# A four-layer adaptive transformer block on one core: dense mixture with rows asked a block ahead, weight loads spread, gate logits as 512-column products and four up-products early

## What was changed

Five things change, all of them in the dense mixture and its preparation.

1. SP handles, for j = 0 to 7: gates j stored and asked back, then pair j+2 (after the turn of pair j), then, from j = 1, three of the later layers' weight loads. The last load, `wo2`, stands behind the loop.
2. The logits are products with 17 router columns as weights, and the block's 512 columns stream: two products on HT and two on the squares, into bank 7 as 17 rows. ScalarE copies these to `gate_logitT` (`logits_copy`), and TensorE turns them back in four small transposes into bank 6 (`turn_logits`). `rsq` is zero but for its last column, which is one.
3. TensorE's up-products 0 to 3 of block 0 (`mixture_up`), with ScalarE's four hidden units, stand in the preparation of blocks 0 and 1: the first between the logits of block 0 and their turn, the others behind that turn.
4. Steps move within a block: logits stay at f = 4, `logits_copy` at 5, `turn_logits` and `scores` at 6, and root, choice, exponential and gates all at 7.
5. `condrow`, `cent`, `cent_sq`, `route` and `gate_logitT` share one buffer of 17 partitions by 1024 columns (`row_ops`).

SP:

```diff
-            store_gates(0)
-            load_gates(0)
-            store_gates(1)
-            load_gates(1)
-            for g, name in enumerate(("wf", "wi", "wc", "wo", "uf", "ui", "uc", "uo")):
-                sp.dma_start(uraw[:, g], t["L2_ffn_" + name].rearrange("(k p) m -> p k m", p=P)).then_inc(uraw_loaded, 16)
...
-            for j in range(2, NTILE):
-
-                sp.wait_ge(crow_psum, NTILE + j - 1)
-                load_pair(1, j)
+            def load_later(n):
+                for dst, name, order, loaded in later[3 * n:3 * n + 3]:
+                    sp.dma_start(dst, t[name].rearrange(order, p=P)).then_inc(loaded, 16)
+
+            for j in range(NTILE):
+
                 store_gates(j)
                 load_gates(j)
+                if j + 2 < NTILE:
+
+                    sp.wait_ge(crow_psum, NTILE + j + 1)
+                    load_pair(1, j + 2)
+                if j:
+                    load_later(j - 1)
+            sp.dma_start(wo2, t["L2_cond_Wo"]).then_inc(w2_loaded, 16)
```

ScalarE and VectorE:

```diff
+            def logits_copy(j):
+                act.wait_ge(logit_psum, NTILE + NTILE + j + 1)
+                if j:
+
+                    act.wait_ge(logit_turned, NTILE + j)
+                nc.scalar.copy(gate_logitT, banks[7][0:RL]).then_inc(logitT_ready, 1)
...
             square(0)
+            logits_copy(0)
             norm_sqrt(0)
             gate_exp(0)
             gates_copy(0)
+            for f in range(RING):
+                mixture_hidden(0, f)
             square(1)
+            logits_copy(1)
...
-                        if f == 6:
+                        if f == 5:
+                            logits_copy(j + 2)
+                        if f == 7:
                             norm_sqrt(j + 2)
-                        if f == 7:
                             gate_exp(j + 2)
...
-                        if f == 5:
+                        if f == 6:
                             scores(j + 2)
-                        if f == 6:
+                        if f == 7:
                             choose2(j + 2)
-                        if f == 7:
                             gates(j + 2)
```

TensorE (`ffn_tile` goes, and its loop stands in the mixture with the new steps):

```diff
             def logits2(j):
                 pe.wait_ge(x_added, NTILE + j + 1)
...
+                for k in range(KD):
+                    nc.tensor.matmul(banks[7][0:RL], rw[:, 2, k], HT[:, k, cols(j)], start=k == 0, stop=False)
+                pe.wait_ge(sq_ready, j + 1)
+                for k in range(KD):
+                    last = nc.tensor.matmul(banks[7][0:RL], rsq[:, k], sq[:, k], start=False, stop=k == KD - 1)
+                last.then_inc(logit_psum, 1)
+
+            def turn_logits(j):
+                pe.wait_ge(logitT_ready, NTILE + j + 1)
                 for s in range(NSUB):
...
+                    last = nc.tensor.transpose(banks[6][:, s * RL:(s + 1) * RL], gate_logitT[:, s * P:(s + 1) * P], ident[0:RL, 0:RL])
+                last.then_inc(logit_turned, 1)
...
+            def mixture_up(j, f):
+
+                pe.wait_ge(S["hid_ready"], j * E + f + 1)
+                for k in range(KD):
+                    last = nc.tensor.matmul(banks[f % RING][:], v1[:, f, k], HT[:, k, cols(j)], start=k == 0, stop=k == KD - 1)
+                last.then_inc(S["up_psum"], 1)
+
             turn_pair(1, 0)
             logits2(0)
+            pe.wait_ge(w1f_loaded, 2 * 16)
+            mixture_up(0, 0)
+            turn_logits(0)
+            for f in range(1, RING):
+                mixture_up(0, f)
             turn_gates(0)
             turn_pair(1, 1)
             logits2(1)
...
+            turn_logits(1)
             for j in range(NTILE):
...
+                    if f == 6 and j + 2 < NTILE:
+                        turn_logits(j + 2)
```

More of the change, by code:

```diff
@@ L80, in build_program @@
         ones = sb("ones", [P, P])
-        condrow = sb("condrow", [B, D])
+        RL = 17
+        row_ops = sb("row_ops", [RL, 4 * D])
+        condrow = row_ops[0:B, 0:D]
         condT = sb("condT", [P, KD, B])
@@ L165, in build_program @@
         rprod = sb("rprod", [P, KD, B, E])
-        cent = sb("cent", [E, D])
-        cent_sq = sb("cent_sq", [E, D])
+        cent, cent_sq, route = (row_ops[0:E, i * D:(i + 1) * D] for i in (1, 2, 3))
+        gate_logitT = row_ops[:, 0:TILE]
         cent_n = sb("cent_n", [E, 4])
-        route = sb("route", [E, D])
         wsh1 = WB[:, 8192:9216].rearrange("p (k f) -> p k f", k=KD)
@@ L823, in gates_copy, with mixture_hidden @@
                 nc.scalar.copy(gT[:, j % 2], banks[6][0:NSUB * E, 0:P]).then_inc(gT_ready, 1)
+            def mixture_hidden(j, f):
+                hidden(ffn[2], f % RING, j * E + f, ACT.Gelu, v1b[:, f:f + 1], "act_hid")
             square(0)
+            logits_copy(0)
             norm_sqrt(0)
@@ L833, in _ @@
                 for f in range(E):
-                    hidden(ffn[2], f % RING, j * E + f, ACT.Gelu, v1b[:, f:f + 1], "act_hid")
+                    if j or f >= RING:
+                        mixture_hidden(j, f)
                     if f == 1 and j + 1 < NTILE:
@@ L1059, in _ @@
             tile_table(r_inc[0:1, :, NBLK - 1:NBLK])
-            link(V.tensor_tensor(cent_sq[:], cent[:], cent[:], ALU.mult))
-            link(V.tensor_reduce(cent_n[:, 0:1], cent_sq[:], AX_X, ALU.add))
+            link(V.tensor_tensor(cent_sq, cent, cent, ALU.mult))
+            link(V.tensor_reduce(cent_n[:, 0:1], cent_sq, AX_X, ALU.add))
             V.tensor_copy(cent_n[:, 2:3], cent_n[:, 0:1]).then_inc(cent_sum, 1)
@@ L1585, in logits0 @@
                         last.then_inc(logit_turned, 1)
[L1587 to L1608, removed]
-                                                    start=h == 0 and not out_extra, stop=h == n - 1)
-                        last.then_inc(S["hid_used"], 1)
             half_of = lambda m: slice(m * P, (m + 1) * P)
@@ L1692, in turn_pair @@
                 if l == 1 and j:
+                    pe.wait_ge(gT_ready, j)
                     pe.wait_ge(norm_sum, j)
-                    pe.wait_ge(gT_ready, j)
                 for k in range(KD):
@@ L1819, in logits2 @@
                 pe.wait_ge(x_added, NTILE + j + 1)
-                for s in range(NSUB):
-                    o = banks[7][:, s * RL:s * RL + 2 * E]
-                    for k in range(KD):
-                        nc.tensor.matmul(o, HT[:, k, bass.ds(j * TILE + s * P, P)], rw[:, 2, k, 0:2 * E],
-                                         start=s == 0 and k == 0, stop=k == KD - 1, skip_group_check=True)
-                pe.wait_ge(sq_ready, j + 1)
-                for s in range(NSUB):
-                    for k in range(KD):
-                        last = nc.tensor.matmul(banks[7][:, s * RL + 2 * E:(s + 1) * RL], sq[:, k, s * P:(s + 1) * P], ones[:, 0:1],
-                                                start=False, stop=k == KD - 1, skip_group_check=True)
-                last.then_inc(logit_psum, 1)
+                for k in range(KD):
[6 more added lines that the diff above has]
+                pe.wait_ge(logitT_ready, NTILE + j + 1)
+                for s in range(NSUB):
+                    last = nc.tensor.transpose(banks[6][:, s * RL:(s + 1) * RL], gate_logitT[:, s * P:(s + 1) * P], ident[0:RL, 0:RL])
+                last.then_inc(logit_turned, 1)
             def turn_gates(j):
@@ L1858, in gate_work @@
                         logits2(j + 2)
-                ffn_tile(S, E, lambda k: HT[:, k, cols(j)], lambda f, k: v1[:, f, k], lambda h, m: v2[:, h, half_of(m)], j,
-                         bias_sum, gate_work)
+                    if f == 6 and j + 2 < NTILE:
+                        turn_logits(j + 2)
+                for f in range(E + LAG):
+                    if f < E:
+                        if j or f >= RING:
+                            mixture_up(j, f)
+                        gate_work(f)
+                    h = f - LAG
+                    if h == 0:
+                        pe.wait_ge(S["out_free"], j + 1)
+                        bias_sum()
+                    if h >= 0:
+                        pe.wait_ge(S["hid_ready"], j * E + h + 1 + RING)
+                        for m in range(KD):
+                            last = nc.tensor.matmul(banks[4 + m][:], v2[:, h, half_of(m)], hid[:, h % RING],
+                                                    start=False, stop=h == E - 1)
+                        last.then_inc(S["hid_used"], 1)
             pe.wait_ge(ffn[2]["out_done"], NTILE)
```

35 lines of the change are left out of this document (16 added, 19 removed).

## The program it belongs to

```
x_norm = x / max(norm(x), 1e-12)
c_norm = centroids / max(norm(centroids), 1e-12)
logits = x_norm @ c_norm.T + x @ w_route.T          # 8 experts
gates  = softmax over the two largest logits, 0 elsewhere
h      = gelu(x @ w1[e] + b1[e])                    # 256 -> 128 in each of 8 experts
out    = sum over e of gates[e] * (h @ w2[e] + b2[e])   # 128 -> 256
```

## Baseline

| | before |
|---|---|
| median of three runs | 3330.67 us |
| the profiled execution | 3344.83 us |
| its span, first to last instruction | 3343.0 us |
| TensorE busy | 2842.3 us (85%) |
| VectorE busy | 1387.4 us (42%) |
| ScalarE busy | 870.5 us (26%) |
| GpSimd busy | 406.5 us (12%) |
| mean granted TensorE clock | 0.750 |

### One profiled run, no edit

One profiled execution on the slowest core, in us unless ns is written; L12 is line 12 of the kernel. 1 busy time (PEld: TensorE's weight loads), 2 busy tenths in 40 slices (PEclk: granted clock), 3 DMA queues, 4 the chain that ended last, 5 costly groups with the idle time before them and its releaser, 6 DMA issues.

```text
span 3343.0 us, 73661 instructions
## 1 busy us (share of the span) xinstructions
PE 2842.3 (85%) x28192; PEld 2158.1 (65%) x28192; DVE 1387.4 (42%) x6805; ACT 870.5 (26%) x2718; POOL 406.5 (12%) x477
## 2 busy tenths in 40 slices
PE   7888888888888887289999989999658688999888
PEld 5777777777777774078888875568524343487467
DVE  5555555555555554011111115654314455412541
ACT  1222222222222222222222221135312121322332
POOL 1000000000000000701111112234200000000343
PEclk6555555555555556589999999999778789799899
DMA  9980000000000000266666654124431210000023
GB/s 314 375 319 2 2 2 2 2 2 2 2 2 2 2 2 3 102 191 190 191 192 198 199 156 146 66 82 140 134 133 39 76 64 0 0 0 0 22 75 107
DMA packets 218205, 295.95 MB, mean 89 GB/s; under 512 B 57688, under 2 KB 160704, under 8 KB 216704
## 3 DMA queue, kind: packets, MB, share of 16 engines
q1 hardware_dynamic: 200640, 243.80, 22.2%
q0 software_dynamic: 17344, 48.78, 4.0%
HBM read 167.59 MB, written 124.94 MB: 88 GB/s over the span
## 4 chain that ended last, share of the span: by engine, by line
PE 47%; issue 37%; SPq 7%; DVE 4%; DMA 3%; ACT 1%; POOL 1%; another core or an unknown queue 0%; POOLq 0%; DVEq 0%; ACTq 0%
PE bank L1663 8%; PE bank L1675 8%; SPq L419 5%; PE bank L1909 5%; PE bank L1595 3%; PE bank L1608 3%; PE bank L1747 3%; PE bank L1798 2%; PE bank L1809 2%; DMA WB<-expert_rows 2%; PE bank L2010 2%; PE bank L2022 2%; PE bank L1756 1%; PE bank L1650 1%; PE bank L1944 1%
## 5 line engine op out<-in xcount | busy, mean ns | idle before, releaser
L1530 PE MATMUL bank<-h_high,WB 128*128 128x8 f16 x9216 | 422.2, 169 | 87.3 <-DVE h_high L989 67.5
L1530 PEld LDWEIGHTS bank<-h_high,WB 128*128 128x128 f16 x9216 | 335.5, 105 | 204.4 <-DVE h_high L989 165.9
L1530 PE MATMUL bank<-rhpart,WB 128*128 128x8 f16 x6144 | 288.0, 171 | 84.9 <-DVE rhpart L973 84.9
L1530 PEld LDWEIGHTS bank<-rhpart,WB 128*128 128x128 f16 x6144 | 242.1, 106 | 130.8 <-DVE rhpart L973 128.2
L1663 PE MATMUL bank<-WA,WB 128*128 128x256 f32 x1248 | 310.0, 381 | 7.5 <-DMA WA<-in_L_ffn_b 7.5
L1675 PE MATMUL bank<-WB,hid 128*128 128x256 f32 x1248 | 313.8, 379 | 0.0
L1514 PE MATMUL bank<-XT,WB 128*128 128x128 f32 x792 | 304.5, 481 | 0.0
L1530 PE MATMUL bank<-h_low,WB 128*128 128x8 f16 x4608 | 299.4, 171 | 0.0
L1663 PEld LDWEIGHTS bank<-WA,WB 128*128 128x128 f32 x1248 | 238.7, 191 | 40.8 <-issue 7.9
L1675 PEld LDWEIGHTS bank<-WB,hid 128*128 128x128 f32 x1248 | 234.2, 190 | 30.3
L722 ACT ACTIVATE hid<-bank,b_up 128x256 f32<-128x256 f32 x312 | 148.2, 475 | 395.1 <-PE bank L1663 393.9
(11 more groups left out here) (349 smaller groups left out, 4147.4 us busy)
## 6 DMA issues: line engine op xcount, KB each, us to landing
WB<-in_L_ffn_w SPq DMA_DIRECT2D x78, 1024.0 KB, 7.3
tile_rows<-WA SPq DMA_DIRECT2D x32, 2176.0 KB, 19.4
WA<-tile_rows SPq DMA_DIRECT2D x78, 272.0 KB
GB<-gates SPq DMA_DIRECT2D x8, 2048.0 KB
WA<-expert_rows SPq DMA_DIRECT2D x16, 512.0 KB
WB<-expert_rows SPq DMA_DIRECT2D x16, 512.0 KB
WA<-in_L_ffn_b SPq DMA_DIRECT2D x40, 128.0 KB, 8.2
GB<-in_x SPq DMA_DIRECT2D x8, 512.0 KB, 7.7
```

Source lines behind the costliest of these rows:

```text
L1530: last = nc.tensor.matmul(bank[:, m * width + s * B:m * width + (s + 1) * B], wpart[:, g, w, k, m * P:(m + 1) * P], part[a][:, k * B:(k + ...
```

## Forecast, written ahead of the run

TensorE sets the pace but stops once per block for expert rows asked too late. Savings of 33.9 (start), 79.0 (pair 2 to pair 7) and 1.8 (end), together 114.7 us, off the median 3330.67 give 3216; range 3199 to 3254.

## Timing with the edit

Run time went down by 3.3%.

The changed kernel takes **3220.28 us** (median of 4 runs, 3219.98 to 3221.45) where the kernel before takes 3330.45 in the same comparison (3328.39 to 3332.27): a ratio of 0.967, 95% interval 0.9653 to 0.9687. That is 110.2 us less; the forecast was 3216, 114.7 less.

A forecast was written before the change was run, and what follows sets the result against it.

The forecast's parts named there:

- Start, 33.9: Start of the mixture: pair 2 turned at 2419 and not 2452.9 us, 33.9 us saved, bounds 25 and 37.
- Logits, 3.85: Logits per block as 512-column products plus four turns: 3.85 us against 3.49, 0.36 more at full clock.
- The edge, 2.0: Block's edge: TensorE waits 1.0 us for the gates and 1.0 for their copy; bounds together 0 and 5.5.
- The block, 36.0: One mixture block: 34.0 us of TensorE's work, with the edge waits 36.0 us.
- Block 0, 35.4: Block 0 after pair 2's turn: 3.4 us shorter by up-products 2 and 3, 2.8 longer by low clock.
- The end, 1.8: Pair 7's turn to last output sum: warm turn and product save 2.8, gate wait costs 1.0; 1.8 us saved.
- the middle term, 79.0: Turn of pair 2 to that of pair 7: 258.4 us becomes 179.4, saving 79.0.
- (a): Rival, block edge: gates come in time, no waits, 6 x 2.0 us less, 3204; chance 0.12.
- (b): Rival: edge chain becomes the bound, 3.5 us per block plus 2.8 of low clock, 3254; chance 0.17.
- (e): Rival, slower: clock stays at 1.2 GHz through six blocks, 110 us more less 33.9, 3407; chance 0.02.
- (d): Rival: SP's strict order keeps rows from coming earlier, only the start gains, 3293; chance 0.04.
- (c): Rival: drain after each table load, gates 0.8 and copy 1.2 us later per block, 3223; chance 0.03.

The follow-up runs named there:

- the idle products: Changed kernel without early up-products, but with the same four products of pair 0 formed at their places and read by nobody: 3225.11 us, ratio 0.9682.
- weights-first run: Changed kernel with all 14 later weight loads issued between gates 0 and pair 2: 3233.05 us, ratio 0.9712.
- old-logits run: Changed kernel with 32 small logit products again, without copy and turn behind them: 3231.47 us, ratio 0.9708.
- the last run: Changed kernel, turned gates copied before hidden unit 1, logits' copy, turn, scores, root and choice a step earlier, two convolution steps moved out of the edge: 3211.54 us.
- choose-early run: Changed kernel with the logits' copy, turn, scores and root one step earlier and the choice at step 6: 3219.25 us, ratio 0.9668.
- rows-late run: Changed kernel with each pair asked for behind the gates of the block before it, weights still spread: 3308.84 us, ratio 0.9935.
- rows-only run: Kernel before with SP's new order alone, rows asked a block ahead and weights three per block: 3230.92 us, ratio 0.9704.

## Afterwards

### Why the prediction was right

It was right in the mechanism and in nearly every term; the forecast time was 4.3 us too favourable. By the trace the saving is 6.4 short of the forecast (108.3 for 114.7), and 5.8 of that sit in one term, the length of the blocks; that the medians came nearer, by 1.9, no row explains.

**What bounded the kernel.** Right. The pair that comes late, and TensorE with nothing else in its order, was the whole of the large wait: the run with the new order alone gained 99 us, the run without it lost 89.

**Start, 33.9: measured 33.5** (65.4 to 31.9). The chain came as worked out: gates 0 at 16.3 us after the first turn (16.1 forecast), pair 2's turn at 31.9 (31.5), behind VectorE's row sum. The sum left out one wait: VectorE stood 0.82 us ahead of choice 1 for the root, which came behind a table load, so that scores to gates took 6.0 us there and not 5.4. The forecast had credited the early products with filling a gap and shortening block 0. That they also hold the clock for pair 1's turn and logits it took for granted; the idle products show that this is 4.3 us of their worth.

**Weights spread, 0.** Right. No wait for them was seen, and the products beside them run at clock 1.00. At the place where it mattered, ahead of pair 2, the weights-first run puts a price on it: 12.8 us.

**Logits, 3.85.** Right to 0.1: 2455.62 to 2459.16 is 3.54, and the turns add 0.35. The clock held, which the old-logits run shows to be the gain in this edit.

**The edge, 2.0: measured 1.76** (0.80 and 0.96). The chain from t, the end of up-product 7 (2470.27 here): gates at t+7.6 (7.9 forecast), TensorE at them at t+6.9 (6.9), copy at t+10.5 (10.8), row sum at t+10.15 (10.4). As forecast, the copy came last. That these waits are real and no artefact of the view is shown by the last run, in which they are gone and the block is 34.9.

**The block, 36.0: measured 36.97.** This is the step that failed, and it failed in "34.0", TensorE's work, not in the waits: 35.2 us busy. The last run shows it without any wait: its block is 34.9 us, all of it TensorE. The forecast stepped 16 groups by 1.72, from three like groups in a row. But around the groups whose stationary operand has 8 rows (the bias), 17 columns (the logits) or 17 rows (the logits' turns), into them, out of them and from the first group behind them, the step is 1.81 to 1.91: 2444.83 to 2446.64, to 2448.55, to 2450.37; 2453.81 to 2455.62; 2457.35 to 2459.16, to 2460.98; 2464.41 to 2466.22 and 2466.57 to 2468.39. These eight cost 0.85 more in a block. Ahead of the two waits, the last product has nothing behind it that overlaps, and counts 1.88: 0.32 more. With 0.03 at the turn that is 1.2, less 0.24 in the waits: the missing 0.97. Why these steps are longer stays open. Another shape alone does not do it: the gates' turn, 32 columns, is entered after 1.72, and so is the pair's turn behind the next group, in the last run (2472.57 to 2474.29, 2474.40 to 2476.12). And in the choose-early run a down-product among its like steps 1.82 behind a wait of 0.21 (2475.35 to 2477.17). The longer steps could have been read in the kernel before: the earlier trace rows has one of 1.81 (1299.26 to 1301.07), and from the bias of block 1 to the down-product behind it, where the view ends, it is 1.91:

```profile
2509.78 1.98 PE L1850 MATMUL bank<-g1T,v2b 8*128 8x512 f32 x4
2511.69 1.55 PE L1608 MATMUL bank<-hid,WA 128*128 128x512 f32 x3
```

**Block 0, 35.4: measured 37.45.** Low clock behind the pause at gates 1 was put at 2.8 us, a turn and one product, by the earlier trace rows. It lasted longer: from turn to the first up-product 10.77 us (2406.48 to 2417.25) for work that takes 6.35 at the higher level (0.90, 1.91, 1.82 and 1.72 by block 1's steps), 4.4 and not 2.8. The rest is the larger steps, as in every block, less shorter waits at its edge (0.39 and 0.96). The clock stayed low longer here, after 6.8 us of idle time, than in before's block 1, after 13.8, so the length of the pause alone does not set it. The rows-late run says the same: after 13.55 us the same four groups of its block 0 take 11.1 us (2420.57 to 2431.68), and after 13.90 the turn and the up-product of its block 1 take 4.3 (2471.31 to 2475.62) for 2.7 at the higher level. What does set it no run tells.

**The end, 1.8: measured 1.6** (93.35 to 91.74). Together 33.5 + 73.2 + 1.6 = 108.3 for 114.7; the middle term, 79.0, is the one mis-sized.

**The rivals.** (a) *No edge waits* fell with 0.80 and 0.96 us in each block; the last run is that case made real. (b) *The edge as the bound* and (e) *slower* fell with clock 1.00 and two gaps of under 1 us each. (d) *Rows not earlier* fell with 33.2 us between request and use; the rows-late run, which is (d) made real, takes 3308.84, and its waits of 13.55 to 15.70 us are nowhere in the change. (c) *A drain after each table load* gave 3223, and the time, 3220, lies nearer to it than to the forecast; it is refuted all the same. The Trainium skill, "ScalarE: Activation LUTs", section "What ACT_TABLE_LOAD costs", gives about 2.66 us for a switch; here the load takes 1.28 (2471.01) and the activation behind it starts at 2472.31, 0.02 after its end, as in the earlier trace rows. The measurement decides. A time that agrees with a rival says nothing until the rival's own row is looked up.

### What to carry to other kernels

Read a queue of requests in the order in which it is written and ask of each what it stands behind: a new order of one queue was worth 99 of 110 us here, and all the rest of the change the other 11, most of them in the start. When a chain of short links on several engines closes a block, removing one link gains next to nothing (0.4 to 0.5 us a block, for the copy and for the choice); all links together gave 2.0 a block. When you sum a block from steps, take each step from rows with the same neighbours, not from a run of like groups, and count the last product ahead of a wait in full.

### What the runs showed of the hardware that was not expected

- The clock falls behind 32 small products even where TensorE does not idle: two groups at 2.97 and 2.62 us instead of 1.98 and 1.88, 0.96 granted over the block. The same program does not always fall: one block in the rows-only run kept 1.00 and took 35.8 us, its neighbours 37.5 and more.
- Around groups with 8 rows, 17 columns or 17 rows in the stationary operand TensorE's steps were 1.81 to 1.91 us instead of the 1.72 of like groups; around the gates' turn, with 32 columns, they were 1.72.
- Products that nobody reads, put into an idle stretch, shortened the kernel by 3.5 us in the medians (3228.57 to 3225.11) and the mixture by 4.2 in the traces, by the clock of what came behind them.
- One and the same code at the start took 31.8, 31.9, 32.7 and 32.8 us in four profiled executions; in the longer two the second half of logits 0 took 2.63 and 2.73 us instead of 1.88.
